# Decay factors by one wide multiply and one wide exponential per channel group in the state-space layers of a 12-layer kernel

## What was changed

The decay factors are made in two steps: VectorE multiplies `delta` by exp(A_log), both broadcast, into the 128x2048 decay tile (`rate`), and ScalarE takes one exponential of the whole tile with scale -1. Rates 0 and 1 are made ahead, rate c+2 behind the work of group c. The zero of column 0 is written into each tile after its exponential. The drive tiles are multiplied by GpSimd in level 2; in level 0 ScalarE copies `u` 16 times into a drive tile, and level 0 too uses one scan of 128x2048 for each group. The gate multiplies and the skip term `D * xc`, which were made ahead of the scans, are made behind the last sum, on a copy of it, each operation waiting for the one before. `pad` is cleared before the norm and no longer behind it.

```diff
-                link(dve.memset(pad[:, :, :], 0.0))
-                for c in range(IC):
-                    dve.memset(decay[c][:, :, 0:1], 0.0)
-                dve.sem_inc(S.sem("starts"), 1)
...
+                def rate(c):
+                    dve.tensor_tensor(decay[c][:, :, :],
+                                      delta[:, c, :].unsqueeze(1).broadcast_to([P, STATES, P]),
+                                      alog[:, c, :].unsqueeze(2).broadcast_to([P, STATES, P]),
+                                      ALU.mult).then_inc(S.sem("rate"), 1)
+
+                dve.sem_inc(S.sem("u"), 1)
+                rate(0)
+                rate(1)
+                if selective:
+                    dve.wait_ge(S.sem("bc"), 16)
+                for c in range(IC):
+                    b = c % 2
+                    dve.wait_ge(S.sem("decay"), c + 1)
+                    link(dve.memset(decay[c][:, :, 0:1], 0.0))
+                    dve.wait_ge(S.sem("drive"), c + 1)
+                    if c >= 2:
+                        dve.wait_ge(S.sem("summed"), c - 1)
+                    link(dve.tensor_tensor_scan(flat(state[b]), flat(decay[c]), flat(drive[b]), 0.0, ALU.mult,
+                                                ALU.add))
+                    if selective:
+                        link(dve.tensor_tensor(state[b][:, :, :], state[b][:, :, :], bc[:, STATES:, :], ALU.mult))
+                    dve.sem_inc(S.sem("state"), 1)
+                    if c + 2 < IC:
+                        rate(c + 2)
+                dve.wait_ge(S.sem("summed"), IC)
+                link(dve.tensor_copy(y[:, :, :], py[:, :].rearrange("p (c t) -> p c t", c=IC)))
                 dve.wait_ge(S.sem("gate"), 1)
                 link(dve.tensor_tensor(gate[:, :, :], gate[:, :, :], pg[:, :].rearrange("p (c t) -> p c t", c=IC),
                                        ALU.mult))
-                for c in range(IC):
-                    dve.tensor_scalar(skip[:, c, :], xc[:, c, :], dskip[:, c:c + 1], None, ALU.mult)
...
                 if selective:
-                    link(dve.tensor_tensor(y[:, :, :], sums, skip[:, :, :], ALU.add))
+                    for c in range(IC):
+                        link(dve.scalar_tensor_tensor(y[:, c, :], xc[:, c, :], dskip[:, c:c + 1], y[:, c, :],
+                                                      ALU.mult, ALU.add))
                     link(dve.tensor_tensor(y[:, :, :], y[:, :, :], gate[:, :, :], ALU.mult))
                 else:
-                    link(dve.tensor_tensor(y[:, :, :], sums, gate[:, :, :], ALU.mult))
-                    link(dve.tensor_tensor(y[:, :, :], y[:, :, :], skip[:, :, :], ALU.add))
+                    link(dve.tensor_tensor(y[:, :, :], y[:, :, :], xc[:, :, :], ALU.mult))
+                    link(dve.tensor_tensor(y[:, :, :], y[:, :, :], gate[:, :, :], ALU.mult))
+                    for c in range(IC):
+                        link(dve.scalar_tensor_tensor(y[:, c, :], xc[:, c, :], dskip[:, c:c + 1], y[:, c, :],
+                                                      ALU.mult, ALU.add))
...
@@ ScalarE @@
-                act.activation(alog[:, :, :], alog[:, :, :], ACT.Exp).then_inc(S.sem("a"), 1)
-                act.wait_ge(S.sem("a"), 1)
-                act.activation(alog[:, :, :], alog[:, :, :], ACT.Copy, scale=-1.0).then_inc(S.sem("a"), 1)
+                act.activation(alog[:, :, :], alog[:, :, :], ACT.Exp).then_inc(S.sem("minus_a"), 1)
                 softplus_scalar(act, S, mag)
...
                 for c in range(IC):
-                    for n in range(STATES):
-                        act.activation(decay[c][:, n, 1:], delta[:, c, 1:], ACT.Exp, scale=alog[:, c, n:n + 1]).then_inc(
-                            S.sem("decay"), 1)
+                    if not selective:
+                        if c >= 2:
+                            act.wait_ge(S.sem("state"), c - 1)
+                        act.activation(drive[c % 2][:, :, :], u[:, c, :].unsqueeze(1).broadcast_to([P, STATES, P]),
+                                       ACT.Copy).then_inc(S.sem("drive"), 1)
+                    act.wait_ge(S.sem("rate"), c + 1)
+                    act.activation(decay[c][:, :, :], decay[c][:, :, :], ACT.Exp, scale=-1.0).then_inc(
+                        S.sem("decay"), 1)
...
@@ GpSimd @@
+            if selective:
+                @block.gpsimd
+                def _(pool):
+                    pool.wait_ge(S.sem("u"), 1)
+                    pool.wait_ge(S.sem("bc"), 16)
+                    for c in range(IC):
+                        if c >= 2:
+                            pool.wait_ge(S.sem("state"), c - 1)
+                        pool.tensor_tensor(drive[c % 2][:, :, :], u[:, c, :].unsqueeze(1).broadcast_to([P, STATES, P]),
+                                           bc[:, 0:STATES, :], ALU.mult).then_inc(S.sem("drive"), 1)
```

More of the change, by code:

```diff
@@ L2542, in softplus_vector @@
     link(dve.tensor_tensor(delta[:, :, :], delta[:, :, :], mag[:, :, :], ALU.add))
-    dve.sem_inc(S.sem("delta"), 1)
 def softplus_scalar(act, S, mag):
@@ L2569, in mamba @@
         decay = [S.sb(f"decay{b}", [P, STATES, P]) for b in range(IC)]
-        drive = [S.sb(f"drive{b}", [P, STATES, P]) for b in range(2 if selective else 0)]
-        skip = S.sb("skip", [P, IC, P])
+        drive = [S.sb(f"drive{b}", [P, STATES, P]) for b in range(2)]
         state = [S.sb(f"state{b}", [P, STATES, P]) for b in range(2)]
@@ L2603, in _ @@
                 link = Link(dve, S.sem("dve_link"))
+                link(dve.memset(pad[:, :, :], 0.0))
                 norm_vector(dve, link, S, "n", R.x[:, :], xn[:, :], nw)
                 turn_vector(dve, S, "n", xT, pt)
-                link(dve.memset(pad[:, :, :], 0.0))
-                for c in range(IC):
-                    dve.memset(decay[c][:, :, 0:1], 0.0)
-                dve.sem_inc(S.sem("starts"), 1)
                 dve.wait_ge(S.sem("loads"), loads.total)
@@ L2625, in _ @@
                     link(dve.tensor_tensor(u[:, :, :], xc[:, :, :], xc[:, :, :], ALU.mult))
-                flat = lambda ap: ap[:, :, :].rearrange("p n t -> p (n t)")
-                wide = lambda ap: ap.unsqueeze(1).broadcast_to([P, STATES, P])
+                dve.wait_ge(S.sem("minus_a"), 1)
+                def rate(c):
[12 more added lines that the diff above has]
+                    link(dve.memset(decay[c][:, :, 0:1], 0.0))
+                    flat = lambda ap: ap[:, :, :].rearrange("p n t -> p (n t)")
+                    dve.wait_ge(S.sem("drive"), c + 1)
[10 more added lines that the diff above has]
+                link(dve.tensor_copy(y[:, :, :], py[:, :].rearrange("p (c t) -> p c t", c=IC)))
                 dve.wait_ge(S.sem("gate"), 1)
@@ L2661, in _ @@
-                dve.wait_ge(S.sem("summed"), IC)
-                sums = py[:, :].rearrange("p (c t) -> p c t", c=IC)
-                if selective:
-                    link(dve.tensor_tensor(y[:, :, :], sums, skip[:, :, :], ALU.add))
+                    for c in range(IC):
+                        link(dve.scalar_tensor_tensor(y[:, c, :], xc[:, c, :], dskip[:, c:c + 1], y[:, c, :],
+                                                      ALU.mult, ALU.add))
                     link(dve.tensor_tensor(y[:, :, :], y[:, :, :], gate[:, :, :], ALU.mult))
@@ L2681, in _ @@
                 act.wait_ge(S.sem("loads"), loads.total)
-                act.activation(alog[:, :, :], alog[:, :, :], ACT.Exp).then_inc(S.sem("a"), 1)
-                act.wait_ge(S.sem("a"), 1)
-                act.activation(alog[:, :, :], alog[:, :, :], ACT.Copy, scale=-1.0).then_inc(S.sem("a"), 1)
+                act.activation(alog[:, :, :], alog[:, :, :], ACT.Exp).then_inc(S.sem("minus_a"), 1)
                 softplus_scalar(act, S, mag)
-                act.wait_ge(S.sem("starts"), 1)
-                act.wait_ge(S.sem("a"), 2)
-                act.wait_ge(S.sem("delta"), 1)
+                if not selective:
+                    act.wait_ge(S.sem("u"), 1)
                 for c in range(IC):
-                    for n in range(STATES):
-                        act.activation(decay[c][:, n, 1:], delta[:, c, 1:], ACT.Exp, scale=alog[:, c, n:n + 1]).then_inc(
-                            S.sem("decay"), 1)
+                    if not selective:
+                        if c >= 2:
[5 more added lines that the diff above has]
+                        S.sem("decay"), 1)
             @block.tensor
```

## The program it belongs to

```python
xi, z = jnp.split(x @ W_in, 2, axis=-1)
xc = silu(causal_conv(xi) + b_conv)
delta_lr, B, C = jnp.split(xc @ W_xproj, [r, r + n], axis=-1)
delta = jax.nn.softplus(delta_lr @ W_dt + b_dt)
dA  = jnp.exp(delta[..., None] * -jnp.exp(A_log))
dBx = delta[..., None] * B[:, :, None, :] * xc[..., None]
def step(h, inp):                       # scanned over the 128 tokens
    h = dA_t * h + dBx_t
    y = jnp.einsum('bdn,bn->bd', h, C_t) + D * x_t
y * jax.nn.silu(z) @ W_out
```

## Where the time went without the edit

| | before |
|---|---|
| median of 3 runs | 2883.22 us (2881.49 to 2884.5) |
| profiled execution, its own time | 2884.5 us |
| its span in the profile | 2882.7 us |
| busy: PE / DVE / ACT / POOL | 2369.5 / 1844.9 / 1231.0 / 477.7 us |
| mean granted TensorE clock | 0.913 |
| stage of level 0 | 912.7 to 966.0 us |
| stage of level 2 | 2230.4 to 2305.6 us |

### One profiled run, no edit

How to read it: one execution, slowest core, us unless ns; L and a number is a source line. 1 busy time by engine, 2 the same in 40 slices (tenths; PEclk the granted TensorE clock), 3 DMA queues, 4 the chain that set the end, 5 groups by cost and what they waited for, 6 DMA issues and landing times. The chain is left out here.

```text
span 2882.7 us, 59240 instructions
## 1 busy us (share of the span) xinstructions
PE 2369.5 (82%) x22114; PEld 1473.9 (51%) x22114; DVE 1844.9 (64%) x3087; ACT 1231.0 (43%) x1989; POOL 477.7 (17%) x256
## 2 busy tenths in 40 slices
PE   3399997999994656999993869999995428999978
PEld 3344333665663653666662725555555414555547
DVE  7566666888886416666644157888884737777721
ACT  2145554333332453777772213333330334555542
POOL 0055552000000000000000016665651000000000
PEclk8699999999997886999996989999997767999989
DMA  7467784565651374767641622222221145667626
GB/s 233 164 227 249 243 279 154 158 192 161 189 168 54 134 209 108 167 150 174 159 95 28 231 85 90 89 89 89 89 101 37 43 112 120 148 153 161 151 57 235
DMA packets 255636, 416.40 MB, mean 144 GB/s; under 512 B 32177, under 2 KB 216854, under 8 KB 255354
## 3 DMA queue, kind: packets, MB, share of 16 engines
q1 hardware_dynamic: 255482, 414.17, 49.7%
HBM read 323.26 MB, written 90.85 MB: 144 GB/s over the span
## 5 line engine op out<-in xcount | busy, mean ns | idle before, releaser
L2291 PE MATMUL l2x_kf<-l2x_w,l2x_nin 128*128 128x512 f32 x784 | 342.2, 597 | 6.6 <-DMA l2x_nin<-scratch_nT 6.6
L1485 DVE CUSTOM_DVE_ANT_0 l1x_junk<-l1x_pm,l1x_mrow,l1x_top 128x896 bf16<-128x896 f32 x224 | 247.1, 1149 | 108.7 <-PE l1x_pm L1624 105.9
L1485 DVE CUSTOM_DVE_ANT_0 l3x_junk<-l3x_pm,l3x_mrow,l3x_top 128x896 bf16<-128x896 f32 x224 | 246.1, 1148 | 89.5 <-PE l3x_pm L1624 89.1
L1553 ACT ACTIVATE l1x_prob<-l1x_ring,l1x_mask_col 128x512 f32<-128x512 f32 x392 | 247.8, 684 | 114.9 <-PE l1x_ring L1644 113.7
L1556 ACT ACTIVATE l3x_prob<-l3x_ring 128x512 f32<-128x512 f32 x392 | 213.2, 595 | 162.2 <-PE l3x_ring L1648 162.2
L1270 POOL TENSOR_TENSOR l2x_side_rest<-l2x_side_xin,l2x_side_kp 128x1792 f32<-128x1792 f32 x14 | 50.3, 3593 | 1238.6 <-ACT l2x_side_kp L1242 1238.6
L2291 PEld LDWEIGHTS l2x_kf<-l2x_w,l2x_nin 128*128 128x128 f32 x784 | 148.9, 191 | 191.4 <-issue 189.1
L2273 ACT ACTIVATE l2x_fsq<-l2x_f 128x1024 f32<-128x1024 f32 x98 | 103.6, 1057 | 287.4 <-DVE l2x_f L2238 287.4
L1048 ACT ACTIVATE l0x_att_pt<-l0x_att_pt 128x1024 f32<-128x1024 f32 x99 | 104.7, 1058 | 261.6 <-DVE l0x_att_pt L987 261.6
L2337 POOL TENSOR_TENSOR l2x_gk<-l2x_f,l2x_ks 128x1024 f32<-128x1024 f32 x98 | 182.3, 1896 | 160.2 <-DVEq L2263 160.2
L1092 PE MATMUL l0x_att_pv<-l0x_wv,l0x_att_vin 128*128 128x512 f32 x392 | 194.5, 619 | 1.3 <-DVE l0x_att_tops L975 1.3
(11 more groups left out here) (689 smaller groups left out, 4687.2 us busy)
## 6 DMA issues: line engine op xcount, KB each, us to landing
l1x_kt<-scratch_KS SPq DMA_DIRECT2D x84, 448.0 KB, 9.0
l3x_kt<-scratch_KS SPq DMA_DIRECT2D x84, 448.0 KB, 9.0
scratch_KT<-l0x_max_kf SPq DMA_DIRECT2D x28, 896.0 KB, 6.9
l0x_att_kt<-scratch_KT SPq DMA_DIRECT2D x56, 448.0 KB, 7.4
scratch_KS<-l0x_side_kp SPq DMA_DIRECT2D x14, 1344.0 KB, 13.7
scratch_KS<-l2x_side_kp SPq DMA_DIRECT2D x14, 1344.0 KB, 6.0
l0f_w<-L_ffn_exp_w SPq DMA_DIRECT2D x16, 1024.0 KB, 5.6
l1f_w<-L_ffn_W SPq DMA_DIRECT2D x16, 1024.0 KB, 6.4
```

Of the source, the lines that this page charges most:

```text
L1485: dve.tensor_tensor_reduce(junk[x % 2][:, :, :], pm[x % 2][:, :, 0:SPLIT], mrow[b][:, :].rearrange("p (s k) -> p s k", s=2), 1.0, top[1 - ...
L1553: ins = act.activation(into, scores, ACT.Exp, bias=R.mask_col[:, bass.ds(m * TILES + n // 4, 1)])
L2291: last = pe.matmul(pf[u][:, n, :], nin[b][:, c, t * P:(t + 1) * P], w[:, c, n * BANK:(n + 1) * BANK], start=(c == 0), stop=(c == DC - 1))
```

## A guess before measuring

VectorE's chain from delta to the last state was taken to bound both state-space stages. Level 0's +8.3 us and level 2's +2.2 us on 2883.2 gave 2893.7 us; the prediction was 2893.5 us, range 2886 to 2901.

## On the chip

Change in run time: +0.98%.

| | before | after |
|---|---|---|
| median | 2883.86 us (2881.49 to 2892.83, 4 runs) | 2913.56 us (2912.53 to 2915.99, 4 runs) |
| ratio after to before | | 1.0098, 95% interval 1.0076 to 1.012 |
| span of the profiled execution | 2882.7 us | 2916.3 us |
| mean granted TensorE clock | 0.913 | 0.905 |
| stage of level 0, first load to the next stage's first load | 54.50 us | 64.92 us |

The account below looks back on a forecast made before the run.

Parts of the forecast that it names:

- the two engines slowing each other: Level 2: GpSimd drives and VectorE may slow each other, up to 3 us on top of the 2.2 us loss.
- the forecast's estimate was 4.1: Level 2: one GpSimd drive takes about 4.1 us, estimated from 3.593 us for 1792 columns.
- fits under a scan and the multiply behind it: Level 2: each GpSimd drive of about 4.1 us is hidden beside VectorE's scan and the following multiply.
- Level 0's chain: Level 0, VectorE from u to last state: 27.9 us plus about 1 us for the first exponential, 5.4 us later.
- strongest way to the other side: Rates at one-input pace, some 1 us less each, plus regained TensorE clock in dense stages: about 2886 us; no separate chance.
- The swap in level 2: Level 2, VectorE: four rates replace four drives, equal in form, so the last state stays at 2297.6.
- the table load that the forecast counted into the start: Level 2's start: rate, table load and exponential together last as long as skip and two drives did.
- The finish: Tail behind the last sum: level 0 4.4 instead of 1.5 us, 2.9 more; level 2 about 2.2 us.

## Looking back

### Why the prediction was wrong: a multiply on GpSimd stops VectorE's

The kernel took 2913.56 us after the change and 2883.86 before (ratio 1.0098, 1.0076 to 1.012); the forecast was 2893.5 us within 2886 to 2901, slower with a chance of 0.84. The direction was right, the size a third of what it was.

**Main cause, and the step that failed.** The forecast had level 2 lose 2.2 us, with the four GpSimd drive multiplies (128x2048, both inputs in SBUF) hidden under VectorE's scans, and allowed at most 3 us for the two engines slowing each other. That cost, put at 0 to 3 us, was 17.4 us. Level 2 lost 19.8 us. The rate multiply that costs 2.29 us in level 0, where GpSimd is idle, cost 6.64 us in level 2, since the change starts a drive at the same signal as a rate, and a drive takes 4.5 us (the forecast's estimate was 4.1, which alone would not have mattered). Four such waits of 4.35 us are 17.4 us. With the drives replaced by memsets, for which GpSimd writes the same tiles without reading (the product is left out), the rates were 2.29 us again and the stretch from `u` to the last state fell from 54.45 to 37.07 us, by just that much. With the drives back on VectorE the rates were 2.29 us too, and the chain from the first rate to the last state was 8.07 us shorter with four more multiplies in it. The Trainium skill's page "SBUF — State Buffer", section "Summary: rules for kernel authors", states it as a rule for a VectorE operation with two SBUF inputs while a GpSimd one reads SBUF: "the second one to issue **fully blocks** until the first finishes". The 6.64 us, which are 4.5 and then 2.15, agree.

**There was no good place for the drives either.** The forecast said that a drive "fits under a scan and the multiply behind it". With each drive held back until the rates were done, so that it did fall there, VectorE first stood idle for 4.75 us until the first drive was made, and then the scan or the multiply by C grew (8.63 for 4.42 us, 6.40 for 2.29 us). From the first rate to the last state it was 54.0 us where the changed kernel had 54.3, and the kernel's ratio to the one before was 1.0094 (1.0077 to 1.0111). Everything that VectorE does in that loop but a memset of 0.07 us has two inputs in SBUF, and in both placements the drives added nearly their whole length, about 4.3 us each where VectorE would need 2.29. Other placements were not run.

**Level 0's chain: right.** Forecast: four rates, four scans and memsets, 27.9 us and about 1 us of waiting for the first exponential, 5.4 us more than before. Measured: 28.45 us from the end of `u` to the last scan's end against 23.48, 5.0 us more, with rates of 2.29, scans of 4.42, exponentials of 1.91 us behind one table load of 1.28, and a wait of 0.66 us. The forecast's strongest way to the other side, a rate at the pace of one-input operations and a little granted clock given back, did not come: a rate took 2.29 us like the two-input multiplies of the kernel before, and the mean granted clock was 0.905 against 0.913. Level 0 as a whole was forecast 8.3 us longer and was 10.4.

**The swap in level 2: right but for the collision.** Forecast: the last state unmoved, since four rates replace four drives. With memsets for the drives, and so without the waits, the stretch was 37.07 us, 1.3 us less than the 38.35 before: the gate multiply and the skip products had left it, and the table load that the forecast counted into the start ran at 2274.00, before `u` was made. With those memsets the stage of level 2 was 2.4 us longer than before the change, beside the 2.2 us forecast, though by other parts: 1.3 us less here, 2.3 us of finish, 1.5 us of output projection.

**The finish: right, and it had a consequence that was left out.** Forecast 2.9 and 2.2 us, measured 3.0 and 2.3. (For level 0 the forecast lists a copy, two multiplies and four small operations, 3.5 us by its own prices; its 4.4 us fit the three multiplies that the kernel has.) The slower output projection behind it was put at nothing. But TensorE now stands still for 4.6 us (level 0) and 3.8 us (level 2) ahead of the output projection where it had 1.6 us, and the same 8 matmuls then took 3.56 and 3.45 us instead of 1.99. With the gate and skip products made in VectorE's idle time ahead of the last sum, the projections were at 1.99 us in both stages. That is 3.0 us.

**The sum.** Level 0: 0.65 up to the end of `u` + 4.97 to the last state + 0.22 of sum + 3.00 of finish + 1.56 of output projection + 0.02 = 10.4 us. The 0.65 us came with the input projection, which waited for its weights: it began 5.7 to 5.8 us behind the first load in all five traces with the changed layer and 5.0 us in both with the old one; why stays open. Level 2: 16.1 (the 17.4 of waits less 1.3) + 2.3 + 1.5 = 19.8 us with the rounding. With level 0 as before and level 2 changed the kernel was 1.0065 (1.0043 to 1.0088) of the one before, 18.8 us, and the two stages together grew by 20.0 us: outside them its trace had 2752.3 us against 2751.7 before. No loss outside the stages is seen, though the interval leaves some 5 us open.

### What to carry to other kernels

Before work goes from VectorE to GpSimd, look at what VectorE runs at that time: where its multiplies and scans have two inputs in SBUF and GpSimd reads too, the two take turns, and a 2.29 us multiply that moves to GpSimd costs 4.35 us of VectorE's chain. In these traces such a wait is not shown as idle time: it is in the busy time of the one that waits, so compare the duration of one form with and without the neighbour. And a longer finish between two bursts of matmuls is priced with the slower matmuls behind it.

### What the runs showed of the hardware

**Turns, not sharing.** In the changed kernel, two drives begun at 2275.68 end at 2286.68 and two rates begun at 2275.69 end at 2288.83. Alone they take 8.96 and 4.49 us; 13.14 us is 13.45, their sum, less an overlap of 0.3. A lone drive beside a lone rate gives 4.53 and 6.66 us: the drive loses nothing, the rate waits for its end. Which one waits is set by who begins first: a scan 0.08 us ahead of a drive kept its 4.42 us and the drive took 8.63. Beside a GpSimd memset of 1.81 us the rate kept 2.29 us.

**TensorE's clock after a short stop.** Three stretches of the changed kernel's level 0: the last two sums, the finish, the output projection. Columns: from:to, length, busy us and count of PE, PEld, DVE, ACT, POOL, granted clock, DMA share, GB/s.

```profile
959.00:968.00 9.00, 8.63 (x64) 8.44 (x64) 4.77 (x3) 0.00 (x0) 0.00 (x0) 0.85 0.00 0
968.00:972.00 4.00, 0.00 (x0) 0.00 (x0) 3.76 (x8) 0.00 (x0) 0.00 (x0) 1.00 0.00 0
972.00:976.00 4.00, 3.56 (x8) 2.52 (x8) 0.29 (x2) 0.00 (x0) 0.00 (x0) 0.58 0.00 0
```

The same projection in the kernel before:

```profile
963.00:966.00 3.00, 1.99 (x8) 1.44 (x8) 0.86 (x2) 0.00 (x0) 0.00 (x0) 1.00 0.00 0
```

The row of the stop itself still reads 1.00. The output projection behind 4.6 us without a matmul has 0.58, close to the lower of the two levels (1.2 of 2.4 GHz), and read alone, from 972.2 to 975.0, it has 0.50; 3.56 us is 1.8 times the 1.99 us that the same matmuls took at 1.00 behind a stop of 1.6 us. The sums' 0.85 is a mixture too: 0.50 up to 961.0, behind a stop of 3.1 us, and 1.00 from 963.0 on.

Single sums varied with it. In level 2 of the changed kernel the first three sums of 32 matmuls, behind stops of 7.9 us and more, took 5.73 to 5.75 us at a granted clock of 0.65; the last, behind 1.3 us, took 3.84 us at 1.00. With the drives on VectorE TensorE stood still for 3.9 us ahead of the last sum; that sum took 5.47 us, and the clock in its middle (2325 to 2327) was 0.50. Such sums moved single stages by up to 1.6 us between traces. The last two sums of level 0 took 8.77 to 10.34 us in five traces, all behind the same stop of 3.1 us, with 0.50 up to 961 in the shortest and up to 965 in the longest; why stays open.
